# An attention kernel: every second row of query tiles 4 to 7 transposed by DMA, and side work spaced anew

### What is the reference?

```python
xn = layernorm(x, g_in)
q = (xn @ Wq).reshape(b, n, H, DH).transpose(0, 2, 1, 3) * scale
kv = xn @ Wkv
k, v = (kv[..., :DH], kv[..., DH:])
# the null key and value, from cond, are put before k and v
sim = jnp.einsum('bhid,bjd->bhij', q, k)
...
sim = sim + bias          # bias: the null column beside attn_bias
# causal mask and key mask set sim to -max
attn = jax.nn.softmax(sim, axis=-1)
out = jnp.einsum('bhij,bjd->bhid', attn, v)
out = out.transpose(0, 2, 1, 3).reshape(b, n, INNER)
out = out @ Wo
return x + layernorm(out, g_out)
```

### Which lines change?

Four constants and their uses change. (1) `TURNS_OF_FOUR` tells how many groups of each four rows go by DMA: 0 in tiles 0 to 3, 2 in tiles 4 to 7 (keys 0 to 511 of the rows with odd number), 4 in tiles 8 to 11, 5 from tile 12 on; the last two are what the kernel before does. (2) Tiles 4 to 7 become lifted tiles. (3) Side units from tile 4 on are spaced by `SPACE` and no longer by their number of matmuls, `COST`. (4) In tiles 4 to 7 exp is ordered 4 steps ahead, not 2; SyncE issues the first transposes of tile 4 earlier in its order (`turn_lead`), waits for less before tile 4's first bias load, and loads x later in tiles 0 to 3.

```diff
--- before.py
+++ after.py
@@ -31,9 +31,8 @@
 TP = 4
 SP = 2
 BODY = 8
-LIFT_FROM = 8
-TURN_FROM = 8
-TWICE_FROM = 12
+LIFT_FROM = 4
+TURNS_OF_FOUR = {0: 0, 4: 2, 8: 4, 12: 5}
 APART_FROM = 4
 APART, SPARE = TP - 1, TP
 WIDE_FROM = 8
@@ -221,11 +220,9 @@
         def by_dma(row):
 
             t = row // STEPS
-            if t >= TWICE_FROM and row % ROWS == ROWS - 1:
-                return [range(0, GROUP), range(GROUP, 2 * GROUP)]
-            if t >= TURN_FROM:
-                return [range(0, GROUP)]
-            return []
+            of_four = TURNS_OF_FOUR[max(e for e in TURNS_OF_FOUR if e <= t)]
+            place = (3, 1, 2, 0).index(row % 4)
+            return [range(GROUP * g, GROUP * (g + 1)) for g in range(2) if 4 * g + place < of_four]
 
         def products_of(row):
 
@@ -257,9 +254,13 @@
 
             return 10 if t < 4 else 6 if t < 8 else 4
 
+        def turn_lead(t, h):
+
+            return 9 if bias_slots(t) == 4 else 8 if h == 0 and bias_slots(t - 1) == 4 else 5
+
         def exp_ahead(t):
 
-            return {1: 2, 2: 2, 3: 5, 4: 6}[per_row(t)]
+            return {1: 2, 2: 4, 3: 5, 4: 6}[per_row(t)]
 
         def scores_ahead(t):
 
@@ -330,6 +331,7 @@
         BESIDE = [("q", i) for i in range(8)] + [
             ("k", 0), ("att", 0), ("v", 0), ("att", 1), ("att", 2), ("att", 3), ("out", 0), ("out", 1), ("out", 2),
             ("out", 3), ("x", 0), ("x", 1)]
+        SPACE = {"x": 10, "q": 10, "k": 10, "v": 18, "att": 10, "out": 20}
         COST = {"x": 4, "q": 12, "k": 12, "v": 24, "att": 4, "out": 24}
         PROLOGUE = BESIDE[-2:] + [u for u in BESIDE if u[0] in "qkv"]
         EPILOGUE = [u for u in BESIDE if u[0] in ("att", "out")]
@@ -350,11 +352,12 @@
                 theirs = [(1, "x", b) for b in range(B)] + theirs
             start_at = first_step[STEPS * t + (0 if t + 1 < QT else 9)]
             end_at = first_step[STEPS * t + (STEPS - (3 if t < APART_FROM else 1) if t + 1 < QT else 23)]
-            total, before = sum(COST[e[1]] for e in theirs), 0
+            space = COST if t < APART_FROM else SPACE
+            total, before = sum(space[e[1]] for e in theirs), 0
             for e in theirs:
                 cost = COST[e[1]]
                 at = start_at + before * (end_at - start_at) // total
-                before += cost
+                before += space[e[1]]
                 if t < APART_FROM:
                     beside[at].append((e, 0, cost))
                     continue
@@ -493,7 +496,7 @@
                 if h < S:
                     if t > 0:
 
-                        last = H - S + h if bias_slots(t - 1) == S else H - 1
+                        last = H - S + h if bias_slots(t - 1) == S else H - 4 + 2 * h + 1
                         eng.wait_ge(biased, added(STEPS * (t - 1) + B * last + B - 1))
                 else:
                     eng.wait_ge(biased, added(STEPS * t + B * (h - S) + B - 1))
@@ -530,11 +533,11 @@
             for t in range(QT):
                 for h in range(H):
 
-                    while waiting and waiting[0] <= STEPS * t + 2 * h - 5:
+                    while waiting and waiting[0] <= STEPS * t + 2 * h - turn_lead(t, h):
                         turn_row(waiting[1])
                         waiting = next(rows, None)
                     load_bias(t, h // 4, h % 4)
-                    if h == 3 and t < QT - 2:
+                    if h == (5 if bias_slots(t) == 4 else 3) and t < QT - 2:
                         load_x(t + 2)
                     if h == 7:
                         if t > 1:
@@ -602,7 +605,7 @@
 
                 most = rowmin[:, it % 2, :, 3]
                 if is_lifted(t):
-                    eng.wait_ge(lifts, STEPS * (t - TURN_FROM) + BODY * (it + 1))
+                    eng.wait_ge(lifts, STEPS * (t - LIFT_FROM) + BODY * (it + 1))
                     most = lifted[:, it % 2, :]
                 else:
                     eng.wait_ge(biased, added(STEPS * t + BODY * it + BODY - 1))
@@ -992,7 +995,7 @@
                     most = lifted[:, r // BODY % 2, r % BODY:r % BODY + 1]
                     nc.scalar.activation(most, rowmin[:, r // BODY % 2, r % BODY, 3:4], ACT.Identity, bias=lift
                                          ).then_inc(lifts, 1)
-                    eng.wait_ge(lifts, row - STEPS * TURN_FROM + 1)
+                    eng.wait_ge(lifts, row - STEPS * LIFT_FROM + 1)
                 nc.scalar.activation(ps[:, row % ROWS, 0:(t + 1) * P], ps[:, row % ROWS, 0:(t + 1) * P], ACT.Exp,
                                      bias=most, scale=-1.0, accum_out=rsum[:, t % 2, 0, r % B, r // B:r // B + 1]
                                      ).then_inc(exp_done, 1)
```

### Where does the old version spend its time?

One profiled execution on the slowest core, in us unless ns is written; L12 is line 12 of the kernel. 1 busy time (PEld: TensorE's weight loads), 2 busy tenths in 40 slices (PEclk: granted clock), 3 DMA queues, 4 the chain that ended last, 5 costly groups with the idle time before them and its releaser, 6 DMA issues.

```text
span 1878.0 us, 59870 instructions
## 1 busy us (share of the span) xinstructions
PE 1712.4 (91%) x22806; PEld 1369.2 (73%) x22806; DVE 1619.9 (86%) x4313; ACT 1378.6 (73%) x2865; POOL 942.6 (50%) x1326
## 2 busy tenths in 40 slices
PE   3689998898989989999998999999999999999997
PEld 2578776677778777777776877876877777787774
DVE  7687887888888978888889899899899898989995
ACT  3587776676777767777777787787787787778784
POOL 3254433232322216677675665566576466557454
PEclk9799999999999999999999999999999999999999
DMA  4033333232322316878778768677677677667873
GB/s 142 28 92 86 86 94 91 72 103 73 114 78 95 108 55 142 184 180 177 169 172 178 161 163 189 150 173 193 165 176 202 161 159 190 165 167 185 187 165 74
DMA packets 358623, 260.35 MB, mean 139 GB/s; under 512 B 310017, under 2 KB 316673, under 8 KB 355330
## 3 DMA queue, kind: packets, MB, share of 16 engines
q1 hardware_dynamic: 356256, 247.78, 53.9%
q10 hardware_dynamic: 2082, 8.73, 2.2%
HBM read 164.18 MB, written 8.39 MB: 92 GB/s over the span
## 4 chain that ended last, share of the span: by engine, by line
PE 61%; DVE 19%; issue 9%; ACT 6%; DMA 3%; POOL 2%; DVEq 0%; POOLq 0%; SPq 0%; ACTq 0%
PE tp L752 16%; PE tp L845 13%; DVE ps L1345 8%; PE sp L833 7%; PE sp L835 6%; PE op L869 5%; PE op L873 4%; PE op L871 4%; DVE ptl L1098 4%; ACT ps L996 3%; PE tp L833 2%; PE tp L835 2%; DVE qa L1098 2%; ACT pth L946 2%; DMA pt<-hl 1%
## 5 line engine op out<-in xcount | busy, mean ns | idle before, releaser
L946 ACT ACTIVATE pth<-tp 128x512 f16<-128x512 f32 (+3 forms) x992 | 500.2, 511 | 250.0 <-PE tp L845 224.1
L1098 DVE SCALAR_TENSOR_TENSOR ptl<-tp,pth 128x512 f16<-128x512 f32 (+3 forms) x992 | 576.6, 582 | 9.1 <-ACT pth L946 7.6
L845 PE MATMUL tp<-ident,ps 128*128 128x128 f32 x3200 | 530.7, 279 | 29.7 <-ACT ps L996 25.5
L996 ACT ACTIVATE ps<-ps,lifted 128x1152 f32<-128x1152 f32 (+7 forms) x256 | 417.4, 1631 | 8.3
L869 PE MATMUL op<-v,pth 128*128 128x64 f16 x3200 | 381.9, 194 | 26.9 <-DVE ptl L1098 25.9
L845 PEld LDWEIGHTS tp<-ident,ps 128*128 128x128 f32 x3200 | 367.2, 142 | 46.6 <-DVE ptl L1098 20.8
L869 PEld LDWEIGHTS op<-v,pth 128*128 128x128 f16 x3200 | 298.1, 99 | 139.8 <-DVE ptl L1098 70.5
L1345 DVE CUSTOM_DVE_ANT_0 ps<-sp,bs,rowmin 128x512 f32<-128x512 f32 (+3 forms) x515 | 340.3, 661 | 64.3 <-PE sp L835 31.3
L873 PE MATMUL op<-v,ptl 128*128 128x64 f16 x3200 | 379.0, 193 | 0.0
L871 PE MATMUL op<-v,pth 128*128 128x64 f16 x3200 | 378.4, 193 | 0.0
L674 POOL CAST hl<-ps 128x512 f16<-128x512 f32 x288 | 176.7, 614 | 393.2 <-ACT ps L996 393.0
(11 more groups left out here) (151 smaller groups left out, 3598.6 us busy)
## 6 DMA issues: line engine op xcount, KB each, us to landing
bs<-in_fside_16xSxS SPq DMA_DIRECT2D x16, 1024.0 KB, 5.6
bs<-in_fside_16xSxS SPq DMA_DIRECT2D x16, 960.0 KB, 5.5
bs<-in_fside_16xSxS SPq DMA_DIRECT2D x16, 896.0 KB, 4.8
bs<-in_fside_16xSxS SPq DMA_DIRECT2D x16, 832.0 KB, 5.2
bs<-in_fside_16xSxS SPq DMA_DIRECT2D x16, 768.0 KB, 4.7
bs<-in_fside_16xSxS SPq DMA_DIRECT2D x16, 704.0 KB, 4.9
bs<-in_fside_16xSxS SPq DMA_DIRECT2D x16, 640.0 KB, 4.6
bs<-in_fside_16xSxS SPq DMA_DIRECT2D x16, 576.0 KB, 4.8
```

The lines of the kernel that those rows point to most:

```text
L845: ins = nc.tensor.transpose(unit_bank(n)[:, i * P:(i + 1) * P], ps[:, row % ROWS, kb * P:(kb + 1) * P], ident[:, :])
L946: return nc.scalar.activation(dst, src, ACT.Copy, scale=scale)
L996: nc.scalar.activation(ps[:, row % ROWS, 0:(t + 1) * P], ps[:, row % ROWS, 0:(t + 1) * P], ACT.Exp, bias=most, scale=-1.0, accum_out=rsum[ ...
L1098: return nc.vector.scalar_tensor_tensor(out=dst, in0=src, scalar=scale, in1=hi_half, op0=ALU.mult, op1=ALU.subtract)
```

### How long did it take before?

| what | value |
|---|---|
| median of three runs | 1879.38 us (1878.18 to 1883.01) |
| profiled execution | 1879.78 us, span 1878.0 us |
| busy share of the span | TensorE 91%, VectorE 86%, ScalarE 73%, GpSimd 50% |
| mean granted TensorE clock | 0.979 |
| exp of tiles 0 to 7 (not lifted) | until 707 us |
| exp of tiles 8 to 15 (lifted) | 711 us to 1848 us |
| DMA transposes | 288, 3.2 us from issue to landing (median) |
| DMA engines busy, 335 to 706 us | 28%, 87 GB/s |
| DMA engines busy, 712 to 920 us | 80%, 175 GB/s |

### Faster or slower?

Change in run time: -1.5%.

The changed kernel takes 1851.04 us (1850.44 to 1851.86, four runs) against 1879.76 us: a ratio of 0.9845, 95% interval 0.9828 to 0.9862, or 28.7 us less. The forecast was 1842 us, 37 us less, in a range of 1829 to 1857.

A forecast was written before the change was run, and what follows sets the result against it. The prediction took TensorE, busy 91%, to bound tiles 4 to 7, where the change acts most. It summed 1879.4 - 36 (DMA relief) - 1 (spacing) = 1842 us, 8 times in 10 between 1829 and 1857.

The forecast's parts named there:

- TensorE bounds tiles 4 to 7: Tiles 4 to 7, about 405 us: TensorE is the bounding engine, busy 91%, ahead of VectorE at 86%.
- 256 transposes are 40 us of TensorE: Tiles 4 to 7: TensorE loses 256 transposes, at most 0.175 us each, 45 us in all, taken as 40 us.
- VectorE loses 44 us, ScalarE nothing, GpSimd gains 114: Tiles 4 to 7: VectorE loses 64 remainders, ScalarE swaps 38 us of copies for 37 of lifts, GpSimd gains 64 splits.
- Nearly all of TensorE's 40 us should leave the path: Tiles 4 to 7: 36 us saved, the rest going to waits for ScalarE and to uneven rows.
- Earlier exp gives the split and the transpose the lead they need: Tiles 4 to 7: exp ordered earlier lets split and DMA transpose land in time; no separate size given.
- The spacing gives 1 us, with 5 either way: Tiles 4 to 15: new spacing of side units moves TensorE's waits behind them about, 1 us gained, 5 either way.
- The rival: Tiles 4 to 7: late DMA transposes cost 51 us against 40 saved, about 1890 us; chance of slower by over 0.3%: 0.03.

### Why was the prediction right in direction and 9 us off in size?

**The main cause.** The kernel is 28.7 us faster mostly for what goes with the DMA transposes, not for them. With everything but DMA (exp 4 steps ahead in tiles 4 to 7, the side units, which are the projections and the like, spaced anew, SyncE's order) it took 1858.54 us, 20.4 us less than before; exp ahead by itself gave 9.0 us of that, since TensorE no longer waits 15.3 us for it. The DMA groups, added last, brought 7.5 us. The parts do not simply add up: DMA without the three others took 1981.19 us, 102 us more than before, and DMA with SyncE's new order but without the new place of exp and the new spacing 1884.41 us, 5.8 us more than before.

**TensorE bounds tiles 4 to 7: held.** It was busy 377.58 of 416.2 us there (the forecast put these tiles at about 405 us), and the 25.2 us that these tiles lost are 23.3 us less busy and 1.9 us less idle time.

**256 transposes are 40 us of TensorE: mis-sized, they are 24 us.** The forecast divided the transposes' busy time by their count, 0.175 us, and took off a little. Busy time counts each group of up to four to the recorded end of its last transpose (279 ns long), while the next instruction already runs. From the start of each matmul to the start of the next, idle left out, the 828 recorded transposes of tiles 4 to 7 took 97.05 us before, 117 ns each, and the 576 left took 72.69 us, 126 ns each: 24.4 us less, or 97 ns for each that went. The Trainium skill's "TensorE: Matmul & The Clock Gate", section "Part 4: PE-mode transpose", gives about 275 ns for a transpose within a kernel (of bfloat16). This trace agrees with that as a duration (279 ns, float32). As an estimate from the page's figure, 256 of them would be 70 us; the transposes overlap, so that this trace shows 24.4 us.

**VectorE loses 44 us, ScalarE nothing, GpSimd gains 114: ScalarE and GpSimd held (+3 and 106 us over these tiles), VectorE lost 12 us less, 32 us.** The remainders fell as forecast, by 43.3 us (109.1 to 65.8). Part of the 12 us is VectorE's scaling of x and of the output, 6.7 us more in sum with 3 more of them recorded: these instructions slowed from 540 ns (median) to about 760, and took up to 1441 ns beside GpSimd's subtraction for a split. The rest stays open.

**"Nearly all of TensorE's 40 us should leave the path": failed.** Against the kernel with all but DMA, TensorE had 25.2 us less work in tiles 4 to 7 and 14.3 us more idle time. Of this, 8.1 us is for score banks: rows became cheap for TensorE, and it came back to two banks that VectorE had not yet emptied (waits of 19.5 us, 11.4 without DMA). Another 5.4 us is for the one bank of the side units (13.3 us, 7.9 without DMA). With a third score bank in these tiles the waits for score banks fell below 2 us and the kernel took 1841.55 us. The forecast compared busy shares with tiles 8 and 9, where TensorE holds 92%, and did not see that those tiles have a third score bank.

**"Earlier exp gives the split and the transpose the lead they need": half right, and the main condition was missed.** Exp ahead was worth 9.0 us without DMA and 9.1 us with it, mostly because the ordinary transposes no longer wait for exp (15.3 us before). It also gives DMA some lead: with exp put back alone, TensorE waited 6.6 us for DMA transposes, against 0.2 us. But what keeps the kernel from being far slower than before is SyncE's order. With the transposes of tiles 4 to 7 put back 4 rows earlier in it, the kernel took 1974.22 us. There the bias load, its masking, the split behind it, the transpose's issue and the next bias load ran one after the other in a closed ring, 7.6 us for two rows. The description of the change had this reordering backwards and the sum had no term for it. The Trainium skill's "DMA: Bandwidth & Descriptors", section "DMA Transpose (X-bar)", says that the plain DMA transpose is issued from SyncE or ScalarE only. This kernel has it on SyncE, and the trace shows each issue taking 1.23 us or more, in front of the bias loads.

**The spacing gives 1 us, with 5 either way: mis-sized.** Undone alone it cost 9.3 us, about half of it in tiles 4 to 7 and the rest mainly in tiles 9 to 12.

**The rival** was that the chain of exp, split and transpose lands late, at 0.8 us for each of the 64 rows. In the changed kernel it did not: TensorE waited for a DMA transpose once, 0.2 us. With DMA alone it did, but at 102 us and also through bias loads held up behind the transposes.

**Luck.** The forecast came within 9 us only because its errors cancel. DMA's relief was counted at 36 us and brought 7.5 (TensorE's work was sized 16 us too large, and 14 us of what it did lose came back as waits), while exp, spacing and SyncE's order, counted at 1 us, gave 20.4.

### What carries over to other kernels?

Before a transfer is added to a queue that issues in program order, write down what each issue waits for, and what stands behind it. If following that comes back to the same queue, it is a ring, and its time divided by the rows it serves is a floor for the row, and moving the wait later in the order can lift it: here two places later took 123 us off. Price a short matmul from start to start, not by its duration or its group's busy time. When a bound engine is relieved, count the buffers between it and the next engine: the relief may show only as far as they reach.

### What did the runs show of the hardware?

A DMA transpose of 128 x 1024 float16 held SyncE's issue for 1.23 us at least (median 1.24), and a bias load held it for 0.35 us in tiles 4 to 7 of the changed kernel, but for 0.58 us with the transposes put back 4 rows earlier, where that ring was closed (medians); why is open. The transpose landed 3.1 us after its issue (median) at one per two rows with the DMA engines 59% busy, and 3.2 us in the kernel before at one or more per row (DMA engines 80% busy in tiles 8 and 9).

An elementwise VectorE instruction on 128 x 512 float32 (the scaling of x) took 535 to 544 ns in 7 of 8 cases in tiles 4 to 7 of the kernel before, and 1381 and 1441 ns in the changed kernel where GpSimd's subtraction for a split, 1170 ns long, ran beside it.

In tiles 4 to 7 the granted clock was 0.93 on average with the ring closed, where TensorE was idle for 126 of 518 us, and 0.99 in the changed kernel, where it was idle for 37 of 391 us. The clock alternated there between its levels of 2.4 and 1.2 GHz, and TensorE's busy time for the same work was 392.18 us against 354.33. Idle time alone does not settle the clock: with exp put back alone TensorE was idle for 47 of 404 us, and the clock was 1.00.
